# A new order on GpSimd, an earlier first transpose of x, and feed-forward weights spread over more blocks

## What was changed

Three things are changed.

1. GpSimd: the first pair of an addition runs in the block of its exponentials, at the block's end, and the second pair at the head of the next block; the split of the hidden layer stands between them, always behind the second pair. The bias is added at the head of block 0 and no longer at the end of block 1.
2. Start: the first half of x of batch 0 is transposed, copied and split ahead of the weight preparation. The eight heads' folded weight and bias column come from one matmul each in place of two.
3. Feed-forward weights: the nine banks go through the odd blocks 1 to 17 in place of the blocks 1 to 9, the casts to float move from the preparation to the blocks 1, 3 and 5, and the flag is read ahead of block 24 in place of block 16.

```diff
-LAG_BIAS = 17
+LAG_BIAS = 16
...
             def blocks(s):
                 for i in range(BLOCKS):
-                    e, ei = at(s, i, LAG_EXP + 1), (i - LAG_EXP - 1) % BLOCKS
-                    adds = e and ei % 4 > 0
                     t = (i - LAG_LO) % BLOCKS
-                    splits = t < HT and (h := at(s, i, LAG_LO))
-                    if adds:
-                        add_tiles(e, ei // 4, ei % 4, 0)
+                    if (i - 1) % 4 > 0 and (b := at(s, i, LAG_EXP + 1)):
+                        add_tiles(b, (i - LAG_EXP - 1) % BLOCKS // 4, (i - 1) % 4, 1)
+                    if i == 0 and (b := at(s, i, LAG_BIAS)):
+                        add_bias(b)
                     if i == 4 and (b := at(s, i, LAG_RESID)):
                         add_residual(b)
-                    if splits and t == HT - 1:
-                        split_hidden(h, t)
-                    if adds:
-                        add_tiles(e, ei // 4, ei % 4, 1)
-                    if splits and t < HT - 1:
-                        split_hidden(h, t)
-                    if i == 1 and (b := at(s, i, LAG_BIAS)):
-                        add_bias(b)
+                    if t < HT and (b := at(s, i, LAG_LO)):
+                        split_hidden(b, t)
+                    if i % 4 > 0 and (b := at(s, i, LAG_EXP)):
+                        add_tiles(b, i // 4, i % 4, 0)
                     if i == 5 and (b := at(s, i, LAG_STAT)):
                         inverse_deviation(b, 0)
                     if i == 1 and (b := at(s, i, LAG_STAT2)):
                         inverse_deviation(b, 1)
...
             pe.wait_ge(consts_done, 2)
+            pe.wait_ge(xa_loaded, 16)
+            for t in range(T):
+                last = nc.tensor.transpose(ps_m[:, 0, t * P:(t + 1) * P], x_a[:, t, 0:P], ident[:])
+            last.then_inc(xt_ready, 1)
...
-                mm(ps_st[:, 1, g * P:(g + 1) * P].rearrange("p (e j) -> p e j", j=GH)[:, :, j], vq_at[:, h, :],
-                   mid_sb[:, h, 0:DH], start=True, stop=True)
-                last = mm(ps_st[:, 1, NG * P + h:NG * P + h + 1], vq_at[:, h, :], mid_sb[:, h, DH:DH + 1],
-                          start=True, stop=True)
+                last = mm(ps_st[:, 1, g * (P + GH):(g + 1) * (P + GH)].rearrange("p (e j) -> p e j", j=GH)[:, :, j],
+                          vq_at[:, h, :], mid_sb[:, h, :], start=True, stop=True)
...
-                    if i % 4 == 0:
+                    if i % 4 == 0 and number > 0:
                         transpose_x(s, i)
...
-                    if s.trip is None and 1 <= number <= PREP_BANKS:
-                        transpose_weights(number - 1)
-                    if s.trip is None and number == PREP_BANKS + 4:
+                    if s.trip is None and number % 2 == 1 and number < 2 * PREP_BANKS:
+                        transpose_weights(number // 2)
+                    if s.trip is None and number == 2 * PREP_BANKS + 4:
                         sum_low_weights()
...
             blocks(Step(0), False)
             blocks(Step(1), False)
+            blocks(Step(2), False)
             pe.wait_ge(flag_done, 1)
...
-                for s in range(2, NB + 5):
+                for s in range(3, NB + 5):
...
+            high_x(Step(0), 0)
             act.wait_ge(prep_w, 1)
...
+            low_x(Step(0), 0)
             dve.wait_ge(prep_mm, 1)
...
-            for i, (raw, flt) in enumerate(((raw_gate, flt_gate), (raw_up, flt_up), (raw_down, flt_down))):
+            def cast_weights(i):
+                raw, flt = ((raw_gate, flt_gate), (raw_up, flt_up), (raw_down, flt_down))[i]
                 dve.wait_ge(ffn_loaded[i], 16)
                 v.tensor_copy(flt[:], raw[:]).then_inc(prep_cast, 1)
...
-                    if s.trip is None and 1 <= number <= PREP_BANKS:
-                        low_weights(number - 1)
-                    if s.trip is None and number == PREP_BANKS + 2:
+                    if s.trip is None and number % 2 == 1 and number < 2 * PREP_BANKS:
+                        if number < 6:
+                            cast_weights(number // 2)
+                        low_weights(number // 2)
+                    if s.trip is None and number == 2 * PREP_BANKS + 2:
                         largest_low_weights()
-                    if s.trip is None and number == PREP_BANKS + 5:
+                    if s.trip is None and number == 2 * PREP_BANKS + 5:
                         dve.wait_ge(flag_mm, 1)
                         v.tensor_copy(flag[:], ps_f[0:1, 0, 0:1]).then_inc(flag_done, 1)
```

More of the change, by code:

```diff
@@ L363, in blocks @@
                         if i == 6:
-                            if b := at(s, i, LAG_BIAS - 3):
+                            if b := at(s, i, LAG_BIAS - 2):
                                 load_r(b)
@@ L718, in blocks @@
                 for i in range(BLOCKS):
+                    number = s.c * BLOCKS + i
                     key_scores(s, i, 0)
@@ L747, in blocks @@
                         project(s, i)
-                    number = s.c * BLOCKS + i
-                    if s.trip is None and 1 <= number <= PREP_BANKS:
-                        transpose_weights(number - 1)
-                    if s.trip is None and number == PREP_BANKS + 4:
+                    if s.trip is None and number % 2 == 1 and number < 2 * PREP_BANKS:
+                        transpose_weights(number // 2)
+                    if s.trip is None and number == 2 * PREP_BANKS + 4:
                         sum_low_weights()
@@ L871, in blocks @@
                         apply_norm(b, 1, range(2), y_done)
-                    if i % 4 == 0:
+                    if i % 4 == 0 and (s.trip is not None or s.c * BLOCKS + i > 0):
                         high_x(s, i)
@@ L890, in blocks @@
                     number = s.c * BLOCKS + i
-                    if s.trip is None and 1 <= number <= PREP_BANKS:
-                        high_weights(number - 1)
+                    if s.trip is None and number % 2 == 1 and number < 2 * PREP_BANKS:
+                        high_weights(number // 2)
+            high_x(Step(0), 0)
             act.wait_ge(prep_w, 1)
@@ L906, in _, with low_x @@
             v = nc.vector
+            def low_x(s, i):
+                if b := at(s, i, LAG_TX):
+                    dve.wait_ge(xhi_done, b.u(i // 4) + 1)
+                    v.tensor_tensor(xt[:, 1, :], ps_m[:, 0, :], xt[:, 0, :].bitcast(F32), ALU.subtract).then_inc(xlo_done, 1)
             v.memset(eps[:], EPS)
@@ L949, in _ @@
             dve.wait_ge(prep_mm, 5)
-            w_g = ps_st[:, 1, 0:NG * P].rearrange("p (g c) -> p g c", g=NG)
-            w_c = ps_st[:, 1, NG * P:NG * P + H].rearrange("p (g j) -> p g j", g=NG)
+            w_all = ps_st[:, 1, 0:NG * (P + GH)].rearrange("p (g c) -> p g c", g=NG)
+            w_g, w_c = w_all[:, :, 0:P], w_all[:, :, P:P + GH]
             v.tensor_scalar(wg_hi[:], w_g, SCALE, None, ALU.mult)
@@ L978, in largest_low_weights @@
                                 apply_absolute_value=True).then_inc(lo_max_done, 1)
[L980 to L983, removed]
             def low_g(s, i):
```

## The computation

```python
q = einsum('bshr,hdr->bshd', einsum('bshd,hrd->bshr', xh, Vq), Uq) + bq      # k, v alike
attn = softmax(einsum('bqhd,bkhd->bhqk', q, k) / DH ** 0.5)
x = layernorm(x + einsum('bhqk,bkhd->bqhd', attn, v).reshape(x.shape))
wg, wu, wd = w_gate / 127, w_up / 127, w_down / 127
h = silu(einsum('bsd,hd->bsh', x, wg)) * einsum('bsd,hd->bsh', x, wu)
x = layernorm(x + einsum('bsh,dh->bsd', h, wd))
```

## Where the time went without the edit

| what | value |
|---|---|
| time, median of 3 runs (lowest to highest) | 1777.04 us (1775.51 to 1777.14) |
| the profiled execution's time; its span | 1775.5 us; 1773.7 us |
| granted TensorE clock, mean of the span | 0.987 |
| TensorE busy (matmul) | 1675.9 us, 94% |
| GpSimd busy | 1397.3 us, 79% |
| VectorE busy | 1256.5 us, 71% |
| ScalarE busy | 1117.8 us, 63% |
| TensorE busy from 400 to 800 us | 393.09 of 400 us |

### Profiler output for the unedited kernel

The page is one execution under the profiler, slowest core; times in us unless marked ns, Lnnn a source line. Parts: engine busy times, 40 slices in busy tenths (PEclk is TensorE's granted clock), DMA queues, the critical chain, the costliest instruction groups (busy, mean ns, idle before and its releaser), DMA issues.

```text
span 1773.7 us, 31624 instructions
## 1 busy us (share of the span) xinstructions
PE 1675.9 (94%) x9512; PEld 1090.9 (62%) x9512; DVE 1256.5 (71%) x2422; ACT 1117.8 (63%) x2122; POOL 1397.3 (79%) x903
## 2 busy tenths in 40 slices
PE   5778999999999999999999999999999999999986
PEld 4434666666666666666666666666666666666654
DVE  4665777777777777777777777777777777777643
ACT  0345676666666666666676666667666666766643
POOL 0256988888898888889888888988888889888883
PEclk9889999999999999999999999999999999999999
DMA  4554455455545544554554455455445545544200
GB/s 109 96 102 96 87 121 94 98 105 110 110 95 116 106 93 97 110 113 96 112 114 88 95 113 112 93 113 120 83 98 118 108 98 104 121 89 96 64 25 24
DMA packets 117116, 174.81 MB, mean 99 GB/s; under 512 B 18240, under 2 KB 54720, under 8 KB 116928
## 3 DMA queue, kind: packets, MB, share of 16 engines
q1 hardware_dynamic: 116928, 172.62, 47.3%
HBM read 53.02 MB, written 16.78 MB: 39 GB/s over the span
## 4 chain that ended last, share of the span: by engine, by line
PE 56%; issue 16%; POOL 12%; ACT 7%; DVE 6%; DMA 1%; SPq 1%; POOLq 0%; DVEq 0%; ACTq 0%
PE ps_f L696 10%; PE ps_st L621 9%; PE ps_f L710 9%; PE ps_s L600 8%; PE ps_pv L636 8%; POOL tile_sum L417 4%; POOL x L429 4%; PE ps_m L647 4%; ACT probs L816 3%; POOL hid_lo L447 3%; PE ps_m L678 2%; DVE row_neg L997 2%; ACT x L835 1%; PE ps_m L667 1%; DVE hid L1054 1%
## 5 line engine op out<-in xcount | busy, mean ns | idle before, releaser
L997 DVE TENSOR_REDUCE row_neg<-ps_s 128x1 f32<-128x512 f32 x1024 | 693.4, 683 | 302.5 <-PE ps_s L600 295.4
L816 ACT ACTIVATE probs<-ps_st 128x512 f32<-128x512 f32 x1024 | 601.1, 599 | 300.5 <-PE ps_st L621 253.6
L417 POOL TENSOR_TENSOR tile_sum<-tile_sum,probs 128x1024 f32<-128x1024 f32 x256 | 608.4, 2394 | 4.6 <-ACT probs L816 4.6
L621 PE MATMUL ps_st<-g_stack,k_stack 100*128 100x512 f32 x1024 | 451.2, 441 | 2.6 <-issue 2.3
L600 PE MATMUL ps_s<-k_stack,g_stack 98*128 98x512 f32 x1024 | 415.7, 407 | 29.0 <-DMA g_stack<-c_rows 12.1
L696 PE MATMUL ps_f<-x_t,gu_hi 128*128 128x512 f32 x1536 | 423.0, 398 | 5.9 <-DVE tanh_g L1044 3.8
L413 POOL TENSOR_TENSOR tile_sum<-probs 128x1024 f32<-128x1024 f32 x128 | 303.9, 2396 | 102.1 <-ACT probs L816 72.3
L696 PEld LDWEIGHTS ps_f<-x_t,gu_hi 128*128 128x128 f32 x1536 | 287.3, 189 | 81.3 <-DVE tanh_g L1044 6.7
L621 PEld LDWEIGHTS ps_st<-g_stack,k_stack 100*128 100x128 f32 x1024 | 194.9, 190 | 193.4 <-issue 137.3
L636 PE MATMUL ps_pv<-probs,x_v 128*32 128x512 f32 x2048 | 277.1, 613 | 0.0
L447 POOL TENSOR_TENSOR hid_lo<-hid,hid_hi 128x512 fp32r<-128x512 f32 x192 | 246.0, 1288 | 23.0 <-ACT hid_hi L857 23.0
(11 more groups left out here) (113 smaller groups left out, 1622.3 us busy)
## 6 DMA issues: line engine op xcount, KB each, us to landing
k_stack<-xt SPq DMA_DIRECT2D x256, 128.0 KB, 2.5
g_stack<-gt_hi SPq DMA_DIRECT2D x128, 256.0 KB
x_a<-in_L_attn_x SPq DMA_DIRECT2D x32, 512.0 KB, 7.7
k_stack<-xt SPq DMA_DIRECT2D x256, 64.0 KB, 2.1
g_stack<-gt_lo SPq DMA_DIRECT2D x64, 256.0 KB
x_v<-in_L_attn_x SPq DMA_DIRECT2D x64, 256.0 KB, 6.1
x_r<-in_L_attn_x SPq DMA_DIRECT2D x32, 512.0 KB, 6.9
out_x<-x SPq DMA_DIRECT2D x32, 512.0 KB, 2.6
```

What stands on the lines that cost most here:

```text
L417: nc.gpsimd.tensor_tensor(total, total, probs[:, here % RING, heads, :], ALU.add).then_inc(add_done, 1)
L621: mm(ps_st[:, j % 2, :], k_stack[0:ROWS, slot, k * P:(k + 1) * P], g_stack[0:ROWS, slot, :], start=True, stop=True).then_inc(st_ready, 1)
L816: nc.scalar.activation(probs[:, here % RING, j, :], ps_st[:, j % 2, :], ACT.Exp).then_inc(exp_done, 1)
L997: v.tensor_reduce(row_neg[:, g, j, q:q + 1], ps_s[:, q % 2, :], AX.X, ALU.max, negate=True).then_inc(max_done, 1)
```

## On the chip

The edit cost 5.9% of the run time.

The changed kernel takes 1881.76 us (median of 4 runs, 1880.15 to 1882.58), against 1777.09 us for the kernel before, run beside it: a ratio of 1.059, 95% interval 1.0571 to 1.0608. That is 104.7 us more.

A forecast was written before the change was run, and what follows sets the result against it. The prediction took TensorE as the limit in the steady part, with both regular waits hanging on GpSimd. Sum: 1777 + 27 (residual) + 9 (sixth split) - 6 (start) + 1 (flag) = 1808 us, range 1764 to 1836 us.

The forecast's parts named there:

- both its regular waits: TensorE waits on GpSimd: 18.4 us ahead of the probability sums (residual), 10.1 us at the last half of `w_down` (sixth `hid_lo`).
- one addition moves into GpSimd's idle time ahead of the second norm: On GpSimd, one addition goes ahead of the wait for the second norm; the number ahead of residual and sixth split stays.
- The 36 us for the order: GpSimd's new order delays the residual and the sixth split: 27 us and 9 us more.
- 27 for the residual: GpSimd waits for `hid_hi`, so the residual starts 0.9 us later without slack in some 31 batches: 27 us.
- 9 for the split: Sixth split ends 1 to 2 us later, mostly hidden by TensorE's own delay; 0.3 us a batch counted, 9 us.
- The start: Before the steady part: 3.44 us wait and about 4 us of matmuls saved, 1 us given back; 6 us gained.
- 1 us for the flag: The flag comes just before the branch that reads it; priced at 1 us more, an estimate.
- The way to a faster time named against the forecast: VectorE and PSUM buffers absorb the later residual, earlier additions take GpSimd's backlog away: 1764 us; chance of faster 0.27.

## Looking back

### Why the prediction had the direction right and the size wrong

**The main cause.** The kernel became 104.7 us slower because in GpSimd's new order two results that TensorE has no slack for, the residual and the sixth `hid_lo`, each stand one addition of 2.39 us further behind the matmuls that read `tile_sum`. With just these two put back ahead of the additions that now precede them, and everything else of the change kept, the kernel took 1773.0 us in place of 1881.8 us. The new order put into the kernel before took 1885.9 us, and everything but the order 1768.9 us, so the start and the spread weights have no part in the loss.

**That TensorE is the limit and that both its regular waits hang on GpSimd: right.** The changed kernel's matmuls wait 1.78 us a batch for the sixth split, and 0.88, 0.16 and 0.77 us on the way from the residual through VectorE and ScalarE to the sums, 3.59 us in all; the batch grew from 51.56 to 55.15 us.

**That one addition moves into GpSimd's idle time ahead of the second norm, so that no more additions than before stand ahead of the residual and the split: this is the step that failed.** The first addition of a half batch overwrites `tile_sum`, and the matmuls that read the old sums stand late in the same block. It could not run early: GpSimd stood idle for 8.01 us in front of it, and both norms had to queue behind it. In one half batch VectorE's statistics were done at 808.26 us, and `var_eps`, which reads them, began at 810.71 us. The Trainium skill ("Trainium Architecture — The Big Picture", Inside one NeuronCore) says that each engine has one instruction stream of its own and meets the others only through semaphores; the trace agrees, with those 2.45 us spent behind an addition that `var_eps` doesn't depend on. The prediction counted the additions from the end of the old wait for the norm; from the point that now releases GpSimd, the end of the sums, there are six additions to the residual and not five, and four to the sixth split and not three. With `tile_sum` held twice, so that the addition runs early as foreseen, the kernel took 1825.5 us: 56 us of the loss are this wait.

**The 36 us for the order (27 for the residual, 9 for the split): too small even where the addition runs early.** In the kernel with two sums the order still costs 57 us over the kernel with the old order and the rest of the change (1825.5 to 1768.9 us). A batch grew there by 1.7 us (51.55 to 53.25 us), where 1.2 us (0.9 and 0.3) had been counted; the other 5 us or so were lost ahead of the second residual. The mis-sized term is the split's: TensorE's wait at the sixth split was 1.00 us, where 0.3 us had been counted, while GpSimd's wait for `hid_hi` on the way to the residual was 0.85 us, near the 0.9 us foreseen. The prediction saw that GpSimd would wait again for `hid_hi` behind the residual (2.11 us there, 2.12 us in the changed kernel) and took most of it as hidden by TensorE's own delay; it was not hidden. In the changed kernel, with the wait for the sums on top, the residual's share is 43 us (1816.4 us with only the split put back ahead, against 1773.0 us with both): 1.5 us a batch and not 0.9 us.

**The shares don't simply add.** With only the residual put back ahead the kernel took 1858.3 us, with only the split 1816.4 us, so 23 and 65 us were won one by one, and 109 us together. In the first of the two, the wait of 1.81 us at the split was followed in 20 batches by a stretch in which the granted clock fell from the 2.4 GHz level to the 1.2 GHz level, 1.6 us each. Without these 32 us it would have won about 55 us, an estimate, and the two would nearly add up. That the clock makes this difference is read from the trace and was not shown by a run.

**The start: a net gain of 5 us was forecast (6 us less 1 us for the flag), and 7.0 us were measured** with the old order kept. That the two are near is in part luck, as the parts are larger and offset each other. The first residual came 13.5 us sooner there, and 4.0 us of that were left at the second. In the changed kernel VectorE's search for the largest low weight part, now in a later block, holds the scores up for 5.10 us (3.32 us before), and TensorE stands for 3.65 us ahead of the branch that reads the flag (2.25 us before, so 1.4 us more, where 1 us had been put down without a row for it); the rest of the loss was not traced.

**The way to a faster time named against the forecast**, that buffers absorb the later residual and the start is left, did not happen: the waits at both places grew by nearly as much as the two results came later (1.6 and 1.95 us of lateness, 3.6 us a batch).

### What to carry to other kernels

Before an instruction is moved forward on an engine that works in order, look for what it overwrites: its start is bound by the last reader of that buffer, and everything behind it is bound too. Count the work ahead of a critical result from the event that last released the engine, not from the place where the engine used to wait. A result that another engine takes without slack belongs ahead of work that is only due later, also where both fit into the engine's busy share (here 74 to 79%).

### What the runs showed of the hardware that was not expected

With only the residual put back ahead, a single wait of about 1.8 us in TensorE's otherwise full stretch was followed by a fall of the granted clock to its lower level (0.70 and 0.74 in the two windows of 3 us behind it, 20 times between 200 and 1700 us). The changed kernel, with waits of 1.78 us at the same matmuls and others in the block before the sums, had it 4 times. With the sums held twice the wait was 1.00 us, and the granted clock stayed at 1.00 from 200 to 1650 us. What tells these kernels apart was not tried.
